# Moving first-step statistics and a decay chain, and widening the rows of a stored bias ladder

## The edit

The ladder's rows in memory grow from 64 to 128 elements: `rel_dram` becomes (16, 64, 128) in place of (16, 64, 64), `relT` 192 elements wide, the store writes rows of 512 bytes, and the loads read the first 64 elements of each. The groups of tiles for the row statistics are cut at 2, 4, 6, 10 in place of 2, 4, 8, 12, and three of them move to the ends of steps 0, 1 and 2. The three ACT operations and the DVE operations of the decay rate move into step 0, and POOL's `mask_decay` to the end of step 0. POOL's half of `wout_l` (L524) goes to DVE. `wvo_lower` and `wt_lower` move to the ends of steps 1 and 3. Part of POOL's constants move from step 14 to step 15. PE gets idle transposes (`run_in`), 8 in step 1, 12 in step 2 and 8 in step 3, and its wait for POOL's tables moves behind the transposes of q.

```diff
@@ -114,7 +114,7 @@
             nm2 = s1('nm2', [P, 1])
             fixed = s1('fixed', [P, 2])
             warm = s1('warm', [P, 2])
-            stx = s1('stx', [P, 4, 6])
+            stx = s1('stx', [P, 6, 6])
             mvx = s1('mvx', [P, NT, 2])
             vex = s1('vex', [P, NT])
             rsx = s1('rsx', [P, NT])
@@ -155,7 +155,7 @@
                 h0 = s2('h0', [DH, D])
                 hT = s2('hT', [P, KD, DH])
                 w2p = s2('w2p', [P, KD, H])
-                relT = s2('relT', [H, 2 * DH])
+                relT = s2('relT', [H, 3 * DH])
                 goutr = s2('goutr', [P, D])
                 nulls = s2('nulls', [P, 2 * DH + H])
                 nkB, nullb, nvr = nulls[:, 0:DH], nulls[:, DH:DH + H], nulls[:, DH + H:2 * DH + H]
@@ -224,7 +224,7 @@
         bank = [ctx.enter_context(nc.psum_tensor(f'bank{i}', [P, BANK], F32)) for i in range(8)]
         xdram = nc.dram_tensor('slot_x', (ROWS, D), F32, kind='Internal')
         ydram = nc.dram_tensor('slot_y', (SLOTS * P, D), F32, kind='Internal')
-        rel_dram = nc.dram_tensor('rel_scratch', (H, S, S), F32, kind='Internal')
+        rel_dram = nc.dram_tensor('rel_scratch', (H, S, 2 * S), F32, kind='Internal')
         sems = {}
         for n in '''ld_x0 ld_x1 ld_x2 ld_rows ld_qkv ld_q2 ld_out0 ld_out1 ld_att ld_w1 ld_w2 ld_cols ld_nulls ld_mask ld_late st_rel ld_bias ld_u ld_f st_out
                     pc vc p_const p_tables p_ln v_null v_nv  v_ln v_hn
@@ -262,7 +262,7 @@
 
         def score_place(r, c):
             return (bank[3 + 2 * r], 0) if c == LAST_PAIR else (bank[2 - r], c * NK)
-        X_GROUPS = ((0, 2), (2, 4), (4, 8), (8, 12), (12, NT))
+        X_GROUPS = ((0, 2), (2, 4), (4, 6), (6, 10), (10, NT))
 
         def x_groups_for(i):
             return [n for n, (lo, hi) in enumerate(X_GROUPS) if lo <= i < hi][0] + 1 if isinstance(i, int) else len(X_GROUPS)
@@ -362,11 +362,11 @@
             e.dma_start(xs[:, 2:4, :], x_v[:, 2:4, :]).then_inc(sems['ld_x1'], 16)
             e.wait_ge(sems['v_lin'], 1)
             ladder = relT[:, S - 1:2 * S - 1]
-            ladder = bass.AP(tensor=ladder.tensor, offset=ladder.offset, ap=[ladder.ap[0], [-1, S], [1, S]])
+            ladder = bass.AP(tensor=ladder.tensor, offset=ladder.offset, ap=[ladder.ap[0], [-1, S], [1, 2 * S]])
             e.dma_start(rel_dram.ap(), ladder).then_inc(sems['st_rel'], 16)
             e.wait_ge(sems['st_rel'], 16 * 1)
-            by_pair = rel_dram.ap().rearrange('(c r) i j -> i c r j', r=2)
-            e.dma_start(bias[0:S, :, 0:S], rel_dram.ap().rearrange('h i j -> i h j')).then_inc(sems['ld_bias'], 16)
+            by_pair = rel_dram.ap()[:, :, 0:S].rearrange('(c r) i j -> i c r j', r=2)
+            e.dma_start(bias[0:S, :, 0:S], rel_dram.ap()[:, :, 0:S].rearrange('h i j -> i h j')).then_inc(sems['ld_bias'], 16)
             for r in range(2):
                 e.dma_start(bias[S:P, :, 0:S].rearrange('p (c r) j -> p c r j', r=2)[:, :, 1 - r, :], by_pair[:, :, r, :]).then_inc(sems['ld_bias'], 16)
             for n, name in ((3, 't_Wo'), (0, 't_Wq'), (1, 't_Wk'), (2, 't_Wv')):
@@ -490,8 +490,9 @@
                 e.wait_ge(sems['pc'], upto('pc'))
                 diagonal(pair_of[:, :].rearrange('p (a b) -> p a b', b=S), [[-1, 2], [0, S]], 0, 1).then_inc(sems['pc'], 1)
                 e.wait_ge(sems['pc'], upto('pc'))
-                e.iota(iota_j[:, :], pattern=[[1, SLOTS]], base=0, channel_multiplier=0, allow_small_or_imprecise_dtypes=True).then_inc(sems['pc'], 1)
-                e.wait_ge(sems['pc'], upto('pc'))
+                e.iota(iota_j[:, :], pattern=[[1, SLOTS]], base=0, channel_multiplier=0, allow_small_or_imprecise_dtypes=True).then_inc(sems['p_const'], 1)
+
+            def slot_constants():
                 for n in range(WORD):
                     e.memset(powers[:, :].rearrange('p (w n) -> p w n', n=WORD)[:, :, n:n + 1], float(E ** n)).then_inc(sems['pc'], 1)
                     e.wait_ge(sems['pc'], upto('pc'))
@@ -519,10 +520,6 @@
                 e.wait_ge(sems['p_tables'], upto('p_tables'))
                 position_norm(1)
                 key_mask()
-                e.wait_ge(sems['a_wouth'], 1)
-                part = slice(0, HP // 2)
-                e.tensor_tensor(wout_l[:, part, :], raw_out[:, part, :], wout_h[:, part, :].bitcast(F32), ALU.subtract).then_inc(sems['p_tables'], 1)
-                e.wait_ge(sems['p_tables'], upto('p_tables'))
 
             def after_first_projection():
                 e.wait_ge(sems['rn'], NB3)
@@ -555,7 +552,7 @@
                 e.wait_ge(sems['p_tables'], upto('p_tables'))
 
             def after_second_scores():
-                e.wait_ge(sems['v_lower'], 1)
+                e.wait_ge(sems['v_lower'], 2)
 
             def mask_bias(i):
                 e.wait_ge(sems['sim'], due(NS4 * i))
@@ -599,7 +596,7 @@
                         e.tensor_tensor(rn[:, lo:hi], sc[:, lo:hi], half[:, lo:hi], ALU.pow).then_inc(sems['rn'], 1)
                 if live(1) and live(0):
                     mask_bias(i + 1)
-            pipeline(e, body, {-2: after_norm0, -1: after_first_projection, 0: after_first_scores, 1: after_second_scores, 2: mask_decay, NT - 2: route_constants})
+            pipeline(e, body, {-2: after_norm0, -1: after_first_projection, 0: lambda: [after_first_scores(), mask_decay()], 1: after_second_scores, NT - 2: route_constants, NT - 1: slot_constants})
             e.wait_ge(sems['st_zero'], 16 * ZPARTS)
             for b, (t0, n) in enumerate(BATCHES):
                 e.wait_ge(sems['pos'], due(b + 1))
@@ -668,7 +665,6 @@
                 e.wait_ge(sems['v_fold'], 2 + KD)
                 e.activation(wvo_h[:, :, :], wvo_f[:, :, :], ACT.Copy).then_inc(sems['a_tables'], 1)
                 e.wait_ge(sems['a_tables'], upto('a_tables'))
-            before_squares = {-1: before_first_squares, 1: wvo_upper, NT: lambda: x_upper(1)}
 
             def decay_exp():
                 e.wait_ge(sems['v_decay'], 1)
@@ -684,6 +680,8 @@
                 e.wait_ge(sems['v_decay'], 3)
                 e.activation(decay[:, :], decay[:, :], ACT.Exp, scale=col(LND)).then_inc(sems['a_decay'], 1)
                 e.wait_ge(sems['a_decay'], upto('a_decay'))
+
+            before_squares = {-1: before_first_squares, 0: lambda: [decay_exp(), decay_log(), decay_power()], 1: wvo_upper, NT: lambda: x_upper(1)}
 
             def wt_upper():
                 e.wait_ge(sems['ld_late'], 16 * 2)
@@ -778,7 +776,7 @@
                 e.activation(cg[:, :, 0, :], bank[1][0:2, 0:NT * E].rearrange('p (t e) -> p t e', e=E), ACT.Copy).then_inc(sems['cg'], 1)
                 x_upper(0)
 
-            pipeline(e, body, {-1: lambda: wout_upper(1), 0: decay_exp, 1: decay_log, 2: lambda: [decay_power(), wt_upper()], NT - 1: first_x, NT: lambda: router_exp(0), NT + 1: lambda: x_upper(2)})
+            pipeline(e, body, {-1: lambda: wout_upper(1), 2: wt_upper, NT - 1: first_x, NT: lambda: router_exp(0), NT + 1: lambda: x_upper(2)})
             e.wait_ge(sems['x1'], due(NT))
 
             def unit_gate(n):
@@ -965,9 +963,9 @@
                 e.tensor_scalar(col(LND), col(LND), -1.0, None, ALU.mult).then_inc(sems['v_decay'], 1)
                 e.wait_ge(sems['v_decay'], upto('v_decay'))
 
-            def wout_lower():
-                e.wait_ge(sems['a_wouth'], 2)
-                part = slice(HP // 2, HP)
+            def wout_lower(n):
+                e.wait_ge(sems['a_wouth'], n + 1)
+                part = slice(n * HP // 2, (n + 1) * HP // 2)
                 e.tensor_tensor(wout_l[:, part, :], raw_out[:, part, :], wout_h[:, part, :].bitcast(F32), ALU.subtract).then_inc(sems['v_lower'], 1)
                 e.wait_ge(sems['v_lower'], upto('v_lower'))
 
@@ -977,8 +975,8 @@
                 e.wait_ge(sems['v_decay'], upto('v_decay'))
 
             def decay_ready():
-                e.wait_ge(sems['p_tables'], 4)
-            before_retrieval = {3: decay_ready}
+                e.wait_ge(sems['p_tables'], 3)
+            before_retrieval = {0: lambda: [decay_sum(), decay_rate()], 3: decay_ready}
 
             def fold_vo():
                 e.wait_ge(sems['t_fold'], 3)
@@ -996,10 +994,10 @@
                 e.wait_ge(sems['a_tables'], 2)
                 e.tensor_tensor(wt_l[:, :, :], wt_raw[:, :, :], wt_h[:, :, :].bitcast(F32), ALU.subtract).then_inc(sems['v_lower'], 1)
                 e.wait_ge(sems['v_lower'], upto('v_lower'))
-            before_sums = {-1: before_first_sums, 1: lambda: [decay_sum(), row_stats(3)], 2: lambda: [decay_rate(), row_stats(4)], 3: lambda: [wvo_lower(), wt_lower()], NT: lambda: x_lower(1), NT + 1: lambda: router_places(0)}
+            before_sums = {-1: before_first_sums,  NT: lambda: x_lower(1), NT + 1: lambda: router_places(0)}
             before_lower = {LAST_I: lambda: x_lower(2)}
-            before_norms = {0: lambda: [fold_keys(), row_stats(2)]}
-            after_v = {-1: lambda: [wout_lower(), row_stats(1)], 0: fold_vo}
```

(17 more changed lines are left out.)

## The computation

```python
def rel_pos_bias(n, w0, b0, g0, w1, b1, g1, w2, b2, dtype):
    pos = jnp.arange(-n + 1, n, dtype=dtype)[:, None]
    h = jax.nn.silu(ln(pos @ w0 + b0, g0))
    h = jax.nn.silu(ln(h @ w1 + b1, g1))
    h = h @ w2 + b2
    i = jnp.arange(n)
    return jnp.transpose(h[i[:, None] - i[None, :] + n - 1], (2, 0, 1))

# attention: 16 heads of 64, one shared key and value head, one null key
xn = ln(x, g_norm)
q = l2norm(heads(xn @ Wq)) * q_scale
k = l2norm(concat(nk, xn @ Wk)) * k_scale
sim = einsum('bhid,bjd->bhij', q, k) * 8.0 + concat(null_bias, bias)
sim = where(causal, neg, sim); sim = where(mask, sim, neg)
a = ln(heads_joined(softmax(sim) @ v) @ Wout, g_out)

# retrieval: weights decay by distance
decay = jax.nn.sigmoid(decay_logit)
diff = pos[None, :] - pos[:, None]
weights = decay ** maximum(diff - 1.0, 0.0) * (diff > 0)
x = x + (((a @ Wq2.T) @ (a @ Wk2.T).T / 16) * weights) @ (a @ Wv2.T) @ Wo2.T * out_scale

# experts: router over 8, top 2, plus a shared expert; then the dense layer
y = moe(x)
x = x + relu(y @ W1 + b1) @ W2 + b2
```

## The kernel as it stood

| | before |
|---|---|
| median of 3 runs | 513.4 us |
| the profiled execution | 513.86 us |
| its span in the profile | 512.3 us |
| PE busy | 458.7 us (90%) |
| DVE busy | 340.5 us (66%) |
| POOL busy | 276.7 us (54%) |
| ACT busy | 259.4 us (51%) |
| mean granted clock of PE | 0.956 |

### Profiler output for the unedited kernel

How to read it: one execution, slowest core, us unless ns; L and a number is a source line. 1 busy time by engine, 2 the same in 40 slices (tenths; PEclk the granted TensorE clock), 3 DMA queues, 4 the chain that set the end, 5 groups by cost and what they waited for, 6 DMA issues and landing times.

```text
span 512.3 us, 11681 instructions
## 1 busy us (share of the span) xinstructions
PE 458.7 (90%) x4029; PEld 405.6 (79%) x4029; DVE 340.5 (66%) x831; ACT 259.4 (51%) x513; POOL 276.7 (54%) x299
## 2 busy tenths in 40 slices
PE   6778979999999999998978987599899399999997
PEld 3666768888888888987868866599897289898986
DVE  5778978888888888888464474677664335453522
ACT  4634665766666666664624123276664244444442
POOL 5678789798979797978507757000001551606000
PEclk9997989999999999999998698799999889999999
DMA  7561008255463800000102212465742211303001
GB/s 250 102 214 33 1 2 283 98 194 187 147 232 98 281 31 0 13 19 2 32 2 92 104 61 104 123 209 177 243 151 88 83 51 32 104 20 113 26 28 41
DMA packets 51662, 52.16 MB, mean 102 GB/s; under 512 B 6692, under 2 KB 49062, under 8 KB 51624
## 3 DMA queue, kind: packets, MB, share of 16 engines
q1 hardware_dynamic: 48004, 42.98, 26.4%
q0 software_dynamic: 3072, 8.39, 5.1%
q10 hardware_dynamic: 548, 0.28, 0.2%
HBM read 22.03 MB, written 29.62 MB: 101 GB/s over the span
## 4 chain that ended last, share of the span: by engine, by line
PE 52%; POOL 15%; DVE 14%; issue 9%; DMA 4%; ACT 4%; SPq 2%; POOLq 0%; DVEq 0%; ACTq 0%
PE bank L330 7%; PE bank L331 7%; PE bank L332 7%; PE bank L335 5%; PE bank L336 4%; POOL slot_x L608 3%; PE bank L1719 3%; POOL rn L599 3%; POOL sim L594 2%; ACT oT_h L747 2%; POOL pr L579 2%; DVE den L1080 2%; PE bank L1431 2%; PE bank L1460 2%; PE bank L1494 1%
## 5 line engine op out<-in xcount | busy, mean ns | idle before, releaser
L617 POOL DMA_INDIRECT yg<-slot_y,yrow x32 | 34.1, 1065 | 118.7 <-DMA slot_y<-yb 74.2
L599 POOL TENSOR_TENSOR rn<-sc,half 128x6 f32<-128x6 f32 (+1 forms) x48 | 60.1, 1272 | 6.1 <-DVE sc L1055 5.0
L1296 DVE TENSOR_TENSOR hl<-hw,hh 128x512 fp32r<-128x512 f32 x32 | 22.2, 693 | 57.0 <-ACT hw L872 57.0
L870 ACT ACTIVATE hh<-bank,late 128x512 fp32r<-128x512 f32 x32 | 22.0, 688 | 53.5 <-PE bank L1719 42.1
L608 POOL DMA_INDIRECT slot_x<-xs,posi x32 | 32.3, 1010 | 15.4 <-issue 9.1
L335 PE MATMUL bank<-wout_h,oT_h 128*128 128x256 f32 x128 | 33.7, 301 | 7.4 <-DVE oT_l L1066 7.4
L579 POOL TENSOR_TENSOR pr<-pe,rden 128x1024 f32<-128x1024 f32 x16 | 30.4, 1903 | 15.8 <-DVE rden L1083 15.6
L330 PE MATMUL bank<-wqkv_h,xnT_h 128*128 128x384 f32 x96 | 35.9, 374 | 1.9 <-DVE sim L1041 1.2
L562 POOL TENSOR_TENSOR biasm<-bias,mneg 128x1040 f32<-128x1040 f32 x16 | 35.7, 2232 | 2.0 <-DMA bias<-rel_scratch 2.0
L594 POOL TENSOR_TENSOR sim<-sim,mx 128x1040 f32<-128x1040 f32 x16 | 30.9, 1931 | 10.4 <-DVE mx L1044 10.4
L733 ACT ACTIVATE sq<-bank 128x384 f32<-128x384 f32 (+1 forms) x48 | 22.9, 478 | 23.6 <-PE bank L332 23.5
(11 more groups left out here) (313 smaller groups left out, 1550.8 us busy)
## 6 DMA issues: line engine op xcount, KB each, us to landing
slot_x<-zrow SPq DMA_DIRECT2D x4, 4352.0 KB, 14.3
xq<-slot_x SPq DMA_DIRECT2D x40, 128.0 KB, 2.1
slot_y<-yb SPq DMA_DIRECT2D x20, 256.0 KB, 2.4
fstage<-in_f_W SPq DMA_DIRECT2D x4, 512.0 KB, 4.7
out<-p_all SPq DMA_DIRECT2D x8, 256.0 KB, 2.1
xs<-in_x SPq DMA_DIRECT2D x1, 1536.0 KB, 10.3
raw_out<-in_c_Wout SPq DMA_DIRECT2D x2, 512.0 KB, 6.8
stage<-in_m_wgate SPq DMA_DIRECT2D x8, 128.0 KB, 2.1
```

The source lines that it names most:

```text
L599: e.tensor_tensor(rn[:, lo:hi], sc[:, lo:hi], half[:, lo:hi], ALU.pow).then_inc(sems['rn'], 1)
L617: e.indirect_dma_start(out=yg[:, g % 2, r, t, :], out_offset=None, in_=ydram.ap()[:, :], in_offset=bass.IndirectOffsetOnAxis(ap=yrow[:, g ...
```

## A guess before measuring

No engine is saturated in the first 90 us; a chain through DVE, POOL and PE sets the time. Terms 0.5 + 0.8 + 2 + 4 - 3 - 1.3 + 0.4 = 3.4 us gained, so 510.0 us, range 506.5 to 513.0 us.

## Timing with the edit

The edit cost 1.0% of the run time.

| | before | after |
|---|---|---|
| median | 513.51 us (10 runs) | 517.91 us (9 runs) |
| lowest to highest | 512.36 to 534.92 us | 516.76 to 522.82 us |
| ratio to before | | 1.0101, 95% interval 1.0068 to 1.0133 |
| profiled execution, its span | 513.86, 512.3 us | 518.97, 517.4 us |
| mean granted clock of PE | 0.956 | 0.954 |

The account below looks back on a forecast made before the run.

Parts of the forecast that it names:

- rows twice as wide need the same number of packets: Ladder's store in step 0, 5.36 us before: expected to gain about 1 us, little of it arriving at the score sums.
- the statistics lose 1.3 us at their new place: End of step 2 on DVE: the six-tile statistics group moved there was to cost 1.3 us.
- 0.5 us gained in step 3: Step 3: 0.5 us gained, counted with the 3.5 us of step 2 as work leaves the chain.
- The decay chain on DVE: Step 0, ahead of the score sums: ends near 27.5 us, so only 0.5 us of gain is counted.
- The statistics of step 0: Steps 0 and 1: a 1.40 us group leaves the chain, giving 1.3 us; its smaller half costs 0.5 us.
- Idle transposes ahead of the scores of step 1: Eight idle transposes in a wait keep more of PE's clock, 0.75 from 38.4 to 52 us: 2 us gained.
- Step 2 and the end of step 1, with a table load that moved away: Step 2 gains 3.5 us, DVE work at the end of step 1 loses 3 us, the table load gives 0.4 us.
- The rival named in the forecast: Two six-tile groups and decay chain paid in full, clock down: loses 3 + 2.5 + 1 against 4.5 us; no chance given.

## Afterwards

### Why the prediction was wrong

The forecast was 510 us, 3.4 us faster; the kernel took 517.9 us, 1% slower. Two parts of the change caused it: the wide rows of the ladder, and two pieces of DVE's work moved to the ends of steps 2 and 3. With both put back as before, and all the rest of the change kept, the kernel took 511.4 us, level with the 512.6 us of the kernel before beside it (ratio 0.9975, interval 0.9944 to 1.0006). With only the ladder put back it took 516.1 us (ratio 1.0063), with only the two pieces put back 514.4 us (1.0036). The steps of the forecast are judged below by the start of DVE's row sums of the exponents in the traces, one per step. In the profiled pair their lag grows to 9.65 us at step 4: 5.6 us at the start of the score sums of step 0 (1.2 us of it a table that was late in this execution), 0.8 us more in step 0, 0.4 us in steps 1 and 2, and 2.9 us in steps 3 and 4.

**The wide ladder.** The step that failed: rows twice as wide need the same number of packets, so the store was expected to gain about 1 us. It went from 5.36 to 7.76 us. With the wide rows kept but only their first halves stored it took 5.4 us: the bytes cost, not the step. In its middle the store moved 88 GB/s with rows of 512 bytes and 72 to 74 GB/s with rows of 256 bytes, wherever they went, so the wider packets were a fifth faster and there were twice the bytes: 262,144 more, for 2.4 us, from a table that lies in 16 partitions. The Trainium skill, page SBUF — State Buffer, section on the DMA port swizzle, gives partitions 0 to 15 four ports and an asymptote, the rate that long transfers approach, of about 109 GB/s. The store stayed under that in every profile. The Trainium skill, page DMA: Bandwidth & Descriptors, Specifications, asks for at least 512 bytes per transfer for the full rate; the trace agrees in that the rows of 512 bytes moved faster, but that did not pay for the bytes that nothing reads. Behind the store the last load took 5.2 to 6.0 us with the wide rows and 3.9 to 4.1 us in the kernel before, but 4.9 to 5.1 us with narrow rows in the changed kernel; what lengthens it was not settled. The longer wait also comes with a lower clock: in the changed kernel PE has no matmul from 30 to 34 us, and its granted clock is 0.50 from 30 to 40 us. The wide ladder alone, on the kernel before, started the score sums of step 0 3.9 us later and the row sums of step 4 6.0 us later (4.9 us against the profile of the kernel before with only the constants moved), and made the kernel slower by 1.25% (0.58 to 1.93). With the two DVE pieces put back it cost 0.6 points; on the change as it is 0.4 points, where the two intervals overlap.

**Two pieces of DVE's work at the ends of steps 2 and 3**, six tiles of row statistics and the lower part of the router's weights. The forecast had the statistics lose 1.3 us at their new place and gain about their 1.41 us at the old one, and 0.5 us gained in step 3, which the router's piece leaves. Where they stood late, it took 32.3 us from the row sums of step 2 to those of step 4 (four profiles); with the pieces put back 29.1 us (two profiles). Of these 3.2 us, 1.8 us are in the step behind the statistics and 1.4 us in the one behind the router's piece. So the first was sized about right, and the second, taken for a gain, was a loss. The end of a step on DVE stands ahead of the statistics of the attention output, and POOL waits for these (1.8 us in step 3). The router's piece takes 0.17 us where it stood before and 1.52 us where it was put, because a long operation on POOL, the probabilities `pr`, runs beside it. The Trainium skill, SBUF — State Buffer, Terms, calls the ports that DVE and GpSimd share a lock held for a whole instruction; with the narrow ladder `pr` ended at 91.18 us and the router's piece at 91.21 us, which agrees. What leaving the old place gave was the other miss: 1.4 us with the narrow ladder (15.2 in place of 16.6 us between the row sums of steps 1 and 2), and nothing with the wide one (16.6 us either way). So late they cost 1.8 us net with the narrow ladder and 3.2 us with the wide one.

In the times they cost 0.9 points (4.7 us) and 0.65 points (3.3 us). The second fits the trace. Of the first, only 0.4 us stood in the profiled pair at the row sums of step 4, since the kernel with the pieces back was 1.4 us late by step 1 for no reason in its edit, and nearly all of the rest came from the clock late in the kernel; how much of the 0.9 points is the placement is therefore not settled. On the kernel before, the same two moves (there four tiles) made it 0.5% faster. Its trace gains 2.7 us in step 2 and loses 2.2 us in steps 3 and 4, and 1.7 us of the gain is luck: a DVE operation of one column, ahead of anything that was moved, started 0.04 us ahead of a long one on POOL and took 0.16 us, where before it started 0.07 us behind it and took 1.87 us. Without that, by an estimate from these numbers, the row sums of step 4 would have come 1.3 us later than before and not 0.4 us earlier. What the placement costs depends on such meetings, and so on the kernel around it.

The other steps of the forecast:

- The decay chain on DVE was to end near 27.5 us, with 0.5 us gained in step 0. With the ladder narrow again it ended at 28.8 us, as its one-column operation took 1.3 us beside POOL's masking, which itself started 1 us later than before, and the sums started at 28.82 us, 1.2 us after those of the kernel before. In the changed kernel itself nothing ran beside it and it took 0.16 us; the ladder hid it there.
- The statistics of step 0 were to leave the chain, for 1.3 us less 0.5 us. They left it, and the time did not follow: from the first score sums to the row sums of step 0 it is 11.7 us before, 12.5 us after the change and 11.7 us with the narrow ladder. PE's projection ran at half the clock there. Only with that mended, by 46 idle transposes in place of 14, is it 10.1 us.
- Idle transposes ahead of the scores of step 1 were to hold the clock, for 2 us. The scores took 1.16 us in place of 2.01 us, with either ladder, but from the row sums of step 0 to those of step 1 it took 14.8 us after the change and 14.5 us with the narrow ladder, against 14.6 us before. With the narrow ladder, where the clock held (1.00 in place of 0.75 from 38.4 to 52 us), DVE and POOL set the pace. With the wide one the transposes of the probabilities still took 1.97 us, as before. This term of 2 us, over half of the forecast, gave nothing.
- Step 2 and the end of step 1, with a table load that moved away, were to gain 0.9 us net. It is 15.2 us with the narrow ladder, 16.6 us after the change and 16.5 us before. Two other kernels with the order of the kernel before took 17.6 and 17.9 us, so a difference of 1 us between single profiles says little here. The group at the end of step 1 has four tiles and took 1.41 us; the forecast took it for six.
- Not foreseen: PE is free earlier in step 0, so its 14 idle transposes there end early, 5 us before the next projection with the narrow ladder and 8 us in the changed kernel against 1 us before, and the clock falls. With 46 of them (narrow ladder) the projection ran at the full clock and the row sums came 1.6 us earlier; the time did not fall (517.2 us), and why is open.
- The constants moved alone: 511.8 us, level. 2.0 us are gained between steps 14 and 15, and 1.7 us are gone again by the first cast of token positions, with a clock that falls earlier.

The range, 506.5 to 513 us, had no room for a wrong sign on the one transfer that everything waits for. The rival named in the forecast, both DVE groups and the decay chain paid in full while the clock stays down, near 515.5 us, did have its part in it; the transfer was not in it.

### What to carry to other kernels

Before padding the rows of a transfer that the kernel waits for, price the bytes that nobody reads: here rows twice as wide raised the rate by a fifth and the time of the store by 2.4 us. Ask of moved work what the next instruction on that engine releases, and which instruction of the engine it shares ports with runs beside it; a 0.17 us operation became 1.5 us, and in another place 0.1 us of start time decided between 0.16 and 1.87 us. Work that runs off the chain to hold the clock has to end where the wait ends, and when an earlier release moves it, its length has to be set anew.

### What was not expected of the hardware

PE's granted clock late in the kernel went with differences as large as the change's. Between the two casts of token positions, 20.4 to 20.5 us pass in four of the ten profiles, where the clock stays at 1.00, 25.4 to 26.1 us in five, where it is at 0.50 for some 10 us or more, and 23.0 us in one. An earlier delay of 9.6 us came out as 5.1 us that way in the profiled pair. What sets when the clock falls there is open: it differed between kernels whose programs are the same in that stretch. Single executions of one kernel are spread widely too: 509.9 to 515.8 us with the constants alone moved, 512.7 to 519.4 us with the longer idle work; that the late clock spreads them is likely, but only one execution of each was profiled. A difference of 1 or 2 us in the first steps can't be read from a few times of this kernel, and from a trace only where several profiles agree: the stretch from the row sums of step 2 to those of step 4 repeated within 0.3 us between kernels with the same order there, the one from step 1 to step 2 took 16.5 to 17.9 us.
